# Attention's parts: the next store issued ahead of the loads, a table with rows of 4 KB, and scores moved to the head of each fill

### What is the reference?

```python
def _L1_xattn_ref(query, key, value, Wq, Wk, Wv, bq, bk, bv, Wo, bo):
    ...
    q = q.reshape(B, Tq, H, hd).transpose(0, 2, 1, 3)
    k = k.reshape(B, Tk, H, hd).transpose(0, 2, 1, 3)
    v = v.reshape(B, Tk, H, hd).transpose(0, 2, 1, 3)
    scores = jnp.einsum('bhqd,bhkd->bhqk', q, k) / jnp.sqrt(jnp.float32(hd))
    attn = jax.nn.softmax(scores, axis=-1)
    out = jnp.einsum('bhqk,bhkd->bhqd', attn, v)
    out = out.transpose(0, 2, 1, 3).reshape(B, Tq, E)
    return out @ Wo.T + bo

    x = x + _L0_xattn_ref(_layernorm(x, axis=-1), ctx_1024, ctx_1024, ...)
    x = x + _L0_ffn_ref(_layernorm(x, axis=-1), ...)
    x = x + _L1_xattn_ref(_layernorm(x, axis=-1), ctx_1024, ctx_1024, ...)
    ...
```

### What does the change do?

The store of part n+1 is issued before the loads of part n, in `project` and in `attend`; the loads of the third part move from `project` to the head of `attend`. The table in DRAM is laid out by group and piece, and the features of queries and keys are permuted in the weights, so that a load reads 4 KB in a row for each of its 32 partitions where it read four rows of 1 KB. In `fill` the scores for the maxima are interleaved with the first half of the turned scores, where they were interleaved with the second.

```diff
--- before.py
+++ after.py
@@ -274,19 +274,22 @@
                             ALU.subtract).then_inc(s.made, 1)
 
 
-def thirds_sync(nc, c, s, sp, n, turned_jobs=None):
+def thirds_store(nc, c, s, sp, n):
 
     side, g = s.jobs[n]
-    table = c.thirds[side][:, :, g * GN:(g + 1) * GN]
     sp.wait_ge(s.made, s.OPS * (n + 1))
-    sp.dma_start(table, s.pieces[:, n % 2]).then_inc(s.stored[n % 2], 16)
+    sp.dma_start(c.thirds[side][g].rearrange("s m j n -> (m j) s n"), s.pieces[:, n % 2]).then_inc(s.stored[n % 2], 16)
+
+
+def thirds_load(nc, c, s, sp, n, turned_jobs=None):
+
+    side, g = s.jobs[n]
     sp.wait_ge(s.stored[n % 2], 16 * (n // 2 + 1))
     if g >= s.RING:
         sp.wait_ge(turned_jobs, 4 * GT * (g - s.RING + 1))
-    spread = table.rearrange("(j m) s n -> m j s n", j=4)
     for half in range(2):
         for k in range(4):
-            sp.dma_start(s.rings[side][k::4, g % s.RING, half], spread[:, :, s.SLOTS[side][half][k], :]
+            sp.dma_start(s.rings[side][k::4, g % s.RING, half], c.thirds[side][g, s.SLOTS[side][half][k]]
                          ).then_inc(s.landed[side][g % s.RING], 16)
 
 
@@ -319,7 +322,9 @@
         @block.sync
         def _(sp):
             for n in range(thirds.EARLY):
-                thirds_sync(nc, c, thirds, sp, n)
+                thirds_store(nc, c, thirds, sp, n)
+                if n:
+                    thirds_load(nc, c, thirds, sp, n - 1)
 
         @block.gpsimd
         def _(pool):
@@ -474,8 +479,12 @@
 
         @block.sync
         def _(sp):
+            thirds_load(nc, c, thirds, sp, thirds.EARLY - 1)
             for n in range(thirds.EARLY, len(thirds.jobs)):
-                thirds_sync(nc, c, thirds, sp, n, st_psum)
+                thirds_store(nc, c, thirds, sp, n)
+                if n > thirds.EARLY:
+                    thirds_load(nc, c, thirds, sp, n - 1, st_psum)
+            thirds_load(nc, c, thirds, sp, len(thirds.jobs) - 1, st_psum)
 
         @block.tensor
         def _(pe):
@@ -508,18 +517,18 @@
             def fill(s, st, half):
 
                 jobs = (2 * half, 2 * half + 1)
-                if live(st):
-                    for j in range(4):
-                        for n in jobs:
+                for j in range(4):
+                    for n in jobs:
+                        if live(s):
+                            last = score_head(s, n, j)
+                            if j == 3 and not masked:
+                                last.then_inc(scores, 1)
+                        if live(st):
                             turned_head(st, n, j, 0)
                 for j in range(4):
                     for n in jobs:
                         if live(st):
                             turned_head(st, n, j, 1)
-                        if live(s):
-                            last = score_head(s, n, j)
-                            if j == 3 and not masked:
-                                last.then_inc(scores, 1)
                 if masked:
                     for k in range(4):
                         for n in jobs:
@@ -2030,7 +2039,7 @@
         c.table = nc.dram_tensor("table", [T + CAPACITY, P + 64], F32, kind="Internal").ap()
         c.slots_x, c.slots_y = ([nc.dram_tensor(f"{name}{half}", [BLOCKS * P, P], F32, kind="Internal").ap()
                                  for half in range(HALVES)] for name in ("slots_x", "slots_y"))
-        c.thirds = [nc.dram_tensor(f"thirds{side}", [P, 3, T], BF16, kind="Internal").ap() for side in range(2)]
+        c.thirds = [nc.dram_tensor(f"thirds{side}", [NG, 3, 32, 4, GN], BF16, kind="Internal").ap() for side in range(2)]
         c.sum_rows = nc.dram_tensor("sum_rows", [SUMS * P * SUM_PITCH, P], F32, kind="Internal").ap()
         c.sums = [c.sum_rows[k * P * SUM_PITCH:(k + 1) * P * SUM_PITCH, :] for k in range(SUMS)]
         for layer in range(4):
@@ -2059,18 +2068,19 @@
     f["ctxT"] = np.ascontiguousarray(np.asarray(i["ctx_1024"]).reshape(T, P).T)
 
     by_rows = np.arange(P).reshape(4, 4, HD).transpose(1, 0, 2).reshape(P)
-    f["wa"] = np.ascontiguousarray(np.stack([np.stack([at(n, "Wq").T, at(n, "Wk").T, at(n, "Wv").T[:, by_rows],
+    by_dims = np.arange(P).reshape(4, 32).T.reshape(P)
+    f["wa"] = np.ascontiguousarray(np.stack([np.stack([at(n, "Wq").T[:, by_dims], at(n, "Wk").T[:, by_dims], at(n, "Wv").T[:, by_rows],
                                                        at(n, "Wo").T[by_rows]]) for n in range(4)]).transpose(2, 0, 1, 3))
     swap = np.arange(P).reshape(H, 2, HD // 2)[:, ::-1].reshape(P)
-    f["wrot"] = np.ascontiguousarray(np.stack([at(3, k).T[:, swap] for k in ("Wq", "Wk")], 1))
-    f["bcol"] = np.ascontiguousarray(np.stack([at(n, k) for n in range(4) for k in ("bq", "bk")]
-                                              + [at(3, k)[swap] for k in ("bq", "bk")]
+    f["wrot"] = np.ascontiguousarray(np.stack([at(3, k).T[:, swap[by_dims]] for k in ("Wq", "Wk")], 1))
+    f["bcol"] = np.ascontiguousarray(np.stack([at(n, k)[by_dims] for n in range(4) for k in ("bq", "bk")]
+                                              + [at(3, k)[swap[by_dims]] for k in ("bq", "bk")]
                                               + [at(n, "bv")[by_rows] for n in range(4)], 1))
     f["brow"] = np.ascontiguousarray(np.stack([at(n, "bo") for n in range(4)]))
     angle = np.arange(P)[:, None] * (1.0 / 10000.0 ** (np.arange(0, HD, 2) / HD))[None, :]
     cos, sin = (np.tile(fn(angle), (1, 2 * H)).T for fn in (np.cos, np.sin))
     sign = np.where(np.arange(P) % HD < HD // 2, -1.0, 1.0)[:, None]
-    f["rope"] = np.ascontiguousarray(np.stack([cos, sin * sign], 1).astype(np.float32))
+    f["rope"] = np.ascontiguousarray(np.stack([cos, sin * sign], 1)[by_dims].astype(np.float32))
     f["ident"] = np.eye(P, dtype=np.float32)
     later = (np.arange(P)[None, :] > np.arange(P)[:, None]).astype(np.float32)
     f["causal"] = np.ascontiguousarray(np.stack([later, later.T], 1))
```

### What does the profiler show before the change?

The page is one execution under the profiler, slowest core; times in us unless marked ns, Lnnn a source line. Parts: engine busy times, 40 slices in busy tenths (PEclk is TensorE's granted clock), DMA queues, the critical chain, the costliest instruction groups (busy, mean ns, idle before and its releaser), DMA issues. The chain is left out here.

```text
span 1427.1 us, 45496 instructions
## 1 busy us (share of the span) xinstructions
PE 1079.0 (76%) x17751; PEld 824.1 (58%) x17759; DVE 878.1 (62%) x2194; ACT 662.8 (46%) x1633; POOL 546.5 (38%) x997
## 2 busy tenths in 40 slices
PE   6698888999597788699906999965788885576640
PEld 4477766665376677389903777743466665354430
DVE  5577765556576775643364666747776765893335
ACT  4366664222365665256602555543465566352210
POOL 2456411000475520252263555201465410177860
PEclk9699998999778889899956999987798895795555
DMA  7455502900455523023215454210445513503337
GB/s 226 145 166 152 151 22 82 285 1 1 128 155 152 152 73 135 19 90 83 78 42 162 137 154 140 60 61 22 152 142 153 160 33 102 179 28 57 51 41 294
DMA packets 169888, 159.31 MB, mean 112 GB/s; under 512 B 19728, under 2 KB 163152, under 8 KB 168912
## 3 DMA queue, kind: packets, MB, share of 16 engines
q1 hardware_dynamic: 161488, 146.98, 33.5%
q0 software_dynamic: 8192, 9.45, 3.5%
HBM read 106.76 MB, written 49.59 MB: 110 GB/s over the span
## 5 line engine op out<-in xcount | busy, mean ns | idle before, releaser
L607 DVE TENSOR_REDUCE a_m<-psum 128x4 f32<-128x512 f32 x512 | 329.1, 685 | 191.6 <-PE psum L490 85.9
L649 ACT ACTIVATE a_pt<-psum 128x512 f32<-128x512 f32 x512 | 294.0, 600 | 211.8 <-PE psum L538 209.2
L497 PE MATMUL psum<-t_q,t_k 32*128 32x128 bf16 x4096 | 182.2, 227 | 8.4 <-issue 4.4
L490 PE MATMUL psum<-t_k,t_q 32*128 32x128 bf16 x2048 | 120.0, 233 | 80.4 <-DMA t_q<-thirds 72.0
L497 PEld LDWEIGHTS psum<-t_q,t_k 32*128 32x128 bf16 x4096 | 129.5, 98 | 55.9 <-issue 34.7
L547 PE MATMUL psum<-a_pt,v_x 128*32 128x128 f32 x4096 | 154.7, 294 | 3.4 <-issue 2.4
L490 PEld LDWEIGHTS psum<-t_k,t_q 32*128 32x128 bf16 x2048 | 77.2, 95 | 91.7 <-DMA t_q<-thirds 76.7
L547 PEld LDWEIGHTS psum<-a_pt,v_x 128*32 128x32 f32 x4096 | 114.2, 117 | 21.3 <-issue 7.3
L694 POOL CAST max_parts<-a_m 128x16 bf16<-128x16 f32 x128 | 25.4, 198 | 233.5 <-DVE a_m L607 233.2
L538 PE MATMUL psum<-a_mt,minus_sb 32*128 32x128 bf16 x2048 | 111.7, 226 | 1.7 <-issue 1.7
L538 PEld LDWEIGHTS psum<-a_mt,minus_sb 32*128 32x128 bf16 x2048 | 82.9, 100 | 15.4 <-issue 2.5
(11 more groups left out here) (282 smaller groups left out, 2546.9 us busy)
## 6 DMA issues: line engine op xcount, KB each, us to landing
t_k<-thirds SPq DMA_DIRECT2D x256, 128.0 KB, 2.7
t_q<-thirds SPq DMA_DIRECT2D x256, 128.0 KB, 2.8
thirds<-gates SPq DMA_DIRECT2D x64, 384.0 KB, 3.3
sum_rows<-zero_row SPq DMA_DIRECT2D x1, 8448.0 KB, 31.0
end_sums<-sum_rows SPq DMA_DIRECT2D x16, 512.0 KB, 10.0
w_up<-in_f_up SPq DMA_DIRECT2D x1, 4096.0 KB, 16.8
slots_x<-zero_row SPq DMA_DIRECT2D x2, 1536.0 KB, 9.1
e_xb<-slots_x SPq DMA_DIRECT2D x48, 64.0 KB, 1.9
```

The costliest lines, as they stand in the source:

```text
L490: return nc.tensor.matmul(score_bank[job % 3][:, j * P:(j + 1) * P], queries[r, g % 3, 0, j, within(t)], keys[r, g % 3, 0, j, within(t)], ...
L497: nc.tensor.matmul(turned_bank[job % 3][:, j * P:(j + 1) * P], keys[r, g % 3, half, j, within(t)], queries[r, g % 3, half, j, within(t)], ...
L607: nc.vector.reduce_max(m[:, t % 2, 4 * r:4 * r + 4], score_bank[job % 3].rearrange("p (h k) -> p h k", h=4), AX).then_inc(maxed, 1)
L649: nc.scalar.activation(pt[:, t % 2, 4 * r:4 * r + 4, :].rearrange("p h q -> p (h q)"), turned_bank[job % 3], ACT.Exp, scale=scale).then_in ...
```

### How long did it take before?

| | |
|---|---|
| time, median of 3 runs | 1435.0 us (1433.13 to 1447.94) |
| profiled execution's own time, its span | 1428.85 us, 1427.1 us |
| busy PE, PEld | 1079.0 us (76%), 824.1 us (58%) |
| busy DVE, ACT, POOL | 878.1 us (62%), 662.8 us (46%), 546.5 us (38%) |
| L490 PE matmul of the scores, idle before | 80.4 us, of it for the DMA that loads t_q 72.0 us |
| from issue to landing: loads of t_k, of t_q, store | 2.7 us, 2.8 us, 3.3 us |
| L273 POOL, the last piece's subtraction | 1161 ns each |
| first scores (L490) of layers 0, 1 and 3 start at | 55.6, 388.3 and 1020.2 us |
| granted clock, 485 to 504 us (layer 1), 800 to 935 us (layer 2) | 0.82, 1.00 |

### What was expected?

The queue that issues the DMAs was taken to bound layers 1 and 3; twelve waits giving back 2.9 us each make 35 us, the layers' starts sum to nothing, so 1435 - 35 = 1400 us, range 1382 to 1422.

### Did it help?

Change in run time: -3.9%.

The changed kernel takes 1380.55 us (1377.44 to 1388.46) against 1434.97 us before, a ratio of 0.961 with a 95% interval of 0.954 to 0.968.

The account below looks back on a forecast made before the run.

Parts of the forecast that it names:

- The bound: In layers 1 and 3 the queue that issues the DMAs sets the pace: loads of queries start every 18.75 us.
- The order: Store's landing leaves the queue in layers 1 and 3: twelve waits give back 2.9 us each, 35 us.
- 15.3 us for four tiles: In layers 1 and 3, the 18.75 us between loads of queries less the 3.4 us wait: what four tiles need.
- 12.1 us: GpSimd 3 us, store 0.6, loads 5.8, landing 2.7, against three tiles' 11.5 us: 0.5 us stays of each wait.
- The rows of 4 KB: In the loads: rows of 4 KB do not shorten the issue, nearly the same for each DMA; no gain counted.
- The starts of the layers: Third part's loads move behind the block's end: layer 1 saves 3 us, layer 3 may start 4 us later; sum nothing.
- Layer 0: Layer 0, like layer 2, has no wait for parts behind the first and stays as it was.
- The scores at the head of a fill: In the fill, the interleaving moves the same matmuls and is given 1 us at most.

### Why the prediction had the direction right and the gain too small

The change issued the next part's store ahead of this part's loads, gave the table rows of 4 KB, and moved the scores for the maxima to the head of each fill. It was forecast to take the kernel from 1435 to 1400 us, all of it by the store's order. It took 1380.6 us. The main cause is that the sync engine's queue no longer waits for each store to land; the second is the table's rows of 4 KB. The two add up: with the new order and fill but rows of 1 KB the kernel took 1402.1 us (-33.6 us), with the new table alone 1413.8 us (-21.6 us), and with all of the change it gained 54.4 us.

1. **The bound: right.** The sync engine's queue was said to set the pace in layers 1 and 3: store, wait for its landing, eight loads, twice for four tiles. From 395 to 530 us, in layer 1 of the kernel before, the queue waited 35.9 us for its own stores to land and 2.6 us for GpSimd; in the changed kernel it waited 15.5 us there for GpSimd's pieces and for no landing. With TensorE kept busy at full granted clock by matmuls on constants, 4.2 us of them in front of the loads of six groups of each of these layers, the kernel before stayed at 1431.3 us, 0.997 of its time, with an interval that holds 1. The loads of queries still started every 18.6 and 19.3 us in layers 1 and 3, against 19.2 us without the matmuls. The added matmuls held a group at 17.5 us at least, where it had taken 19.0 us, so this run could have shown some 18 us of gain by the clock (an estimate, twelve groups of 1.5 us); 4.4 us came.

2. **The order: the mechanism right, its size right by luck, since two errors cancel.** The forecast took 3 us per part out of the queue and gave 35 us. The gap behind a store went from 3.15 to 0.10 us, GpSimd's waits for stores (16.3 us in layer 1) are gone as forecast, and with rows of 1 KB the groups of layers 1 and 3 took 15.7 us on average, where the forecast had 15.8. But it had made that of 15.3 us for four tiles and 0.5 us of wait. Four tiles need 13.3 us at full clock: the 15.3 us, read as the period less the wait, held TensorE at a granted clock of about half behind every wait. And with tiles that short, three of them (10 us) cover less of the 12.1 us that the forecast itself estimated from the pieces' making to the landing: eleven waits stayed in these layers behind the first groups', of 1.8 us on average with rows of 1 KB and of 1.4 us with rows of 4 KB, and behind some of them the clock still fell. The 33.6 us are those of the order and the new fill together; the order alone was not measured.

3. **The rows of 4 KB: the step that failed.** They were said not to shorten the issue of a load, and were given nothing. They were worth 21.5 us in the changed kernel and 21.6 us in the kernel before. The median issue of a load indeed only went from 605 to 594 ns. But the shortest went from 577 to 447 ns, the eight loads of a part from 6.09 to 5.84 us, the landing of a load from 2.9 to 2.7 us, the issue of a store from 544 to 366 ns: all in the changed kernel, with nothing but the table changed. From the start of a store to the landing of the last load behind it that is 0.3 us in layers 1 and 3 and 1.2 us in layer 0, in a chain that ends in waits of about 1 to 3 us. The forecast took one median for the cost of a burst, and did not ask what the table does to the landing.

4. **How tenths of a microsecond became 21 us.** With rows of 1 KB the granted clock fell to 0.60 and less behind six of the eleven waits within layers 1 and 3, with rows of 4 KB behind two of eleven. In the changed kernel's layer 1 the group with a wait of 2.37 us, and the clock at 0.50 behind it, took 18.5 us; the one with a wait of 1.97 us and the clock at 1.00 took 15.3. When the short waits with rows of 1 KB were filled with matmuls on constants, 11.4 of the 21.5 us came back, by medians whose intervals overlap a little, and layers 1 and 3 took 112.2 and 112.0 us, where they take 112.3 and 112.5 us with rows of 4 KB. Such matmuls can give back no time of waiting, only clock. So in these two layers the clock alone is enough to account for the 9.2 us that the rows gave there, and by the medians it was about half of the whole 21.5 us. The Trainium skill ("TensorE: Matmul & The Clock Gate", the section "HAM oscillation — how this bites in real kernels") tells of a kernel whose waits for DMAs drop TensorE to half rate again and again. The traces here agree, with 0.50 to 0.65 behind such waits. The kernel before shows a case of its own: the clock fell behind all 12 waits of these layers, while the queue was the limit. Of the other half, what the traces place is layer 0, whose attention took 134.7 us with rows of 1 KB and 128.7 us with rows of 4 KB; in all eight traces it took 128.7 to 130.3 us with rows of 4 KB and 131.6 to 139.4 us with rows of 1 KB. With the table alone it was 3.9 us shorter, and the first waits of layers 0 to 2 were 5.9 us shorter together. The rest stays open: of the 27.3 us between the two traced executions of the changed order the attentions hold 15.2, and 6.1 lie between the attentions of layers 1 and 2, a stretch that took from 255.9 to 264.8 us in the eight traces with no clear tie to the table.

5. **The starts of the layers: right in sign.** The third part's loads, moved behind the block's end, were said to save 3 us in layer 1 and cost 4 in layer 3. The first wait went from 9.9 to 7.9 us in layer 1 and from 4.1 to 10.2 us in layer 3. From the last copy into `a_at` of one layer to the first of the next, layer 1 came 4.8 us sooner and layer 3 came 3.1 us later, and layer 2 came 2.8 us later, which was not forecast; over all of the stretches between the attentions nothing was won or lost in sum.

6. **Layer 0: missed, small.** It was said to stay; its attention got 4.4 us shorter, 133.1 to 128.7 us. With the table alone it was 3.9 us shorter.

7. **The scores at the head of a fill: nothing against it.** They were given 1 us at most. Alone they measured 0.9999 of the time before. The changed kernel without them took 1388.9 us and with them 1380.6, but the intervals overlap and the traces show the attentions of layers 0, 1 and 3 equal in sum at 353.5 us; a gain from them is not shown, and one of a few us is not excluded.

### What carries over to other kernels?

A period less a wait is not what the work needs, if the clock fell behind the wait: take the work from a group that had no wait (13.4 to 13.9 us, the last group of each unmasked layer in the kernel before and the changed one, where the forecast used 15.3). A burst of DMAs in one queue is to be costed as a burst, from the first issue to the last landing, and its layout in DRAM can be part of that cost even where the median issue says that it is not. Where waits are down to 1 to 3 us, as here, a few tenths of a microsecond can cost more than their own length, since they also decide whether the next tiles run at half clock; matmuls on constants in the place of the wait show in one run how much of the cost that is.

### What did the runs show of the hardware?

- There was no fixed length of a wait behind which the granted clock fell: it stayed at 1.00 behind one of 2.24 us (rows of 4 KB) and one of 2.10 us (rows of 1 KB), and was 0.57 in the 4 us behind one of 1.57 us (rows of 1 KB).
- A store of the same 384 KB, read from the same tile and written in rows of 1 KB in both layouts, took the queue 544 ns to issue into the old table and 366 ns into the new one, in the median, when it is issued ahead of the loads. In the old order of stores and loads the same two layouts took 602 and 584 ns. Why was not tried.
- Loads of 128 KB in rows of 4 KB were issued in 447 ns at best and in 594 ns in the median, which suggests that a burst is held back by more than its own issue; that was not tried.
